# A ten-stage model kernel: the convolution's kernel, the table of keys and the convolution moved or laid out anew

### Which function is being tuned?

```python
h = tok(x, tok_W, tok_b); h = concat([h, txt], axis=1)
h = h + L0_attn(layernorm(h)); h = h + L0_ffn(layernorm(h))
h = h + L1_attn(layernorm(h)); h = h + L1_ffn(layernorm(h))
# L0_attn: the kernel K depends on the weights alone
inv = 1.0 / (g[:, None] - Lam[None, :])
k00, k01 = einsum('hn,ln->hl', C * B, inv), einsum('hn,ln->hl', C * P, inv)
k10, k11 = einsum('n,ln->l', Q * B, inv), einsum('n,ln->l', Q * P, inv)
K = ifft(c * (k00 - k01 * (k10 / (1.0 + k11)))).real
h1 = irfft(rfft(x, n=2 * L) * rfft(K, n=2 * L))[:, :L]      # causal convolution of each channel
# L0_ffn: h2[n] = sum of the top 2 of 8 experts, each w2 (silu(w1 x) * (w3 x))
# L1_attn, per sample
A = sa[:, :, None] + sb[:, None, :] + einsum('bid,bjd->bij', P * wc, P)
itr = einsum('bij,bjd->bid', softmax(A, axis=2), P)
cat = concat([P, itr]); z = tanh(cat @ w1 + b1); r = sigmoid(cat @ w2 + b2); f = sigmoid(cat @ w3 + b3)
return r * P + f * z
# L1_ffn: keys_table and values_table (8 heads x 4096 rows x 64) meet Wq and Wo, weights alone
```

### Which lines change?

- The chain of stage_ssm_kernel, unchanged, now runs at the head of stage_tokens: TensorE and VectorE go through it before their first sample, and the stage of its own is gone. Its loads stand ahead of the others on the queue.
- stage_conv takes four channels at once: four matmuls with 32 output rows each go to four column groups of TensorE's array (tile_position), into one accumulator of 128 rows, which ScalarE copies once (16 copies in place of 64). The order of the loads changes, the results are stored by the hardware queue after their loads, the split of the experts' weights moves to VectorE alone, in two pieces, and xs is no longer cleared here.
- stage_route gets the clearing of xs (12 stores, waited for before the scatters) and all of stage_keys: its loads come in behind the route's, its table matmuls start when the positions are placed, and its copies and stores run while GpSimd issues the scatters.
- stage_pairs divides the exponentials by their sums before they are turned (three scalings on VectorE, the sums from ScalarE's exponential) in place of a reciprocal and a multiplication behind the attention, loads x2T with one broadcast transfer in place of four, moves the last scaling from ScalarE to GpSimd, spreads the roots' steps over four samples, and runs the scores two samples ahead in place of one. The tail lags 12 samples in place of 9.

```diff
# stage_tokens
+            for t, n in ((par, "par"), (cq, "cq"), (tanr, "tanr"), (tanc, "tanc"), (dft, "dft")):
+                sp.dma_start(t[:], d[n]).then_inc(ssm_in, 16)
...
+            sp.wait_ge(kernel_done, 1)
+            sp.dma_start(d["krev"], kr[:]).then_inc(kernel_out, 16)
+            sp.wait_ge(kernel_out, 16)
...
+            pe.wait_ge(made, 1)
+            for c in range(CH):
+                last = nc.tensor.matmul(ps_k[c][:, 0:4 * (C + 1)], V[:, c * CP:(c + 1) * CP],
+                                        R[:].rearrange("p a b c -> p (a b c)"), start=True, stop=True)
+            last.then_inc(sums, 1)
+            pe.wait_ge(spectrum, 1)
+            for c in range(CH):
+                for z in range(2):
+                    last = nc.tensor.matmul(psk[:, 0:TOK], at_roots[:, c, z], dft[:, c, z],
+                                            start=(c, z) == (0, 0), stop=(c, z) == (CH - 1, 1))
+            last.then_inc(turned, 1)
+            pe.wait_ge(kernel_done, 1)
...
+            v.wait_ge(ssm_in, 80)
+            ch.step(nc.vector.memset(kr[:], 0.0))
...
+            v.sem_inc(made, 1)
+            v.wait_ge(sums, 1)
...
+            v.sem_inc(spectrum, 1)
+            v.wait_ge(turned, 1)
+            ch.link(nc.vector.tensor_copy(kr[:, 0:TOK], psk[:, 0:TOK]))
+            v.sem_inc(kernel_done, 1)
             with v.Fori(0, NB // W) as i:
...
# stage_conv
+            for g in range(NL):
+                src = krev[g * PER * SIDE:(g + 1) * PER * SIDE, 0:TOK]
                 src = bass.AP(tensor=src.tensor, offset=src.offset,
-                              ap=[[1, CP], [TOK + CP, G], [1, TOK]])
-                sp.dma_start(toep[:, g * G:(g + 1) * G, :], src).then_inc(toep_in[g], 16)
-            sp.dma_start(w13[:], d["w13_raw"]).then_inc(w_in, 16)
-            sp.wait_ge(cleared, 1)
-            slots = d["xs"].rearrange("(k p r) e -> k p (r e)", k=4, p=128)
-            for k in range(4):
-                sp.dma_start(slots[k], clear[:]).then_inc(filled, 16)
+                              ap=[[1, CP], [TOK + CP, PER * SIDE], [1, TOK]])
+                sp.dma_start(toep[:, g * PER * SIDE:(g + 1) * PER * SIDE, :], src).then_inc(toep_in[g], 16)
+                if g == 0:
+                    sp.dma_start(x[:], d["xn"].rearrange("b p c e -> p b c e")).then_inc(x_in, 16)
+            for j in range(2):
+                sp.dma_start(w13[:, pairs(j)], d["w13_raw"][:, pairs(j)]).then_inc(w_in[j], 16)
+            for g in range(NL):
+                sp.wait_ge(taken, (g + 1) * PER)
+                for k in range(SIDE):
+                    to = d["conv"][:, g * PER * SIDE:(g + 1) * PER * SIDE].rearrange("b (m k) t -> k b m t", k=SIDE)[k]
+                    sp.dma_start(to, y[k * NB:(k + 1) * NB, g * PER:(g + 1) * PER]).then_inc(stored, 16)
...
+            for j in range(2):
+                v.wait_ge(w_in[j], 16)
+                nc.vector.tensor_copy(high[:, pairs(j)], w13[:, pairs(j)]).then_inc(high_ready, 1)
+                v.wait_ge(high_ready, j + 1)
+                nc.vector.tensor_tensor(low[:, pairs(j)], w13[:, pairs(j)], high[:, pairs(j)].bitcast(F32), ALU.subtract)\
                     .then_inc(low_ready, 1)
...
-                    last = nc.tensor.matmul(ps[h % 8][:, 0:TOK - c * CP], x[:, :, c, h],
-                                            toep[:, h, c * CP:TOK], start=c == 0, stop=c == CH - 1)
+                    for k in range(SIDE):
+                        h = r * SIDE + k
+                        last = nc.tensor.matmul(ps[r % BANKS][k * NB:(k + 1) * NB, 0:TOK - c * CP], x[:, :, c, h],
+                                                toep[:, h, c * CP:TOK], start=c == 0, stop=c == CH - 1,
+                                                tile_position=(0, k * NB))
...
+            for r in range(ROUNDS):
+                act.wait_ge(summed, r + 1)
+
+                nc.scalar.activation(y[:, r], ps[r % BANKS][:, 0:TOK][:, ::-1], ACT.Copy).then_inc(taken, 1)
...
# stage_route
+            sp.wait_ge(clear_ready, 1)
+            slots = d["xs"].rearrange("(k p r) e -> k p (r e)", k=CLEARS, p=128)
+            for k in range(CLEARS):
+                sp.dma_start(slots[k], clear[:]).then_inc(cleared, 16)
+            sp.dma_start(wq[:], d["wq_pk"]).then_inc(loaded, 16)
+            sp.dma_start(keys[:], d["pk_keys"]).then_inc(loaded, 16)
+            sp.dma_start(proj[:], d["head_proj"]).then_inc(loaded, 16)
+            for h in range(2):
+                sp.dma_start(raw[:, h], d["tableT"][h]).then_inc(raw_in[h], 16)
...
+            sp.wait_ge(lowered, 3)
+            for j in range(2):
+                sp.dma_start(d["score_w"][:, j * C:(j + 1) * C].rearrange("h c l k -> c h (l k)"),
+                             both_keys[:].bitcast(F32).rearrange("c h l k -> c h (l k)")).then_inc(score_out, 16)
+            for h in range(HEADS):
+                for k in range(2):
+                    sp.wait_ge(taken[k], (h + 1) * QUADS // 2)
+                sp.dma_start(d["table"][h], new[:, h % 2]).then_inc(new_out[h % 2], 16)
+                if h + 2 < HEADS:
+                    sp.dma_start(raw[:, h % 2], d["tableT"][h + 2]).then_inc(raw_in[h % 2], 16)
...
+            pe.wait_ge(scaled, 1)
+            pe.wait_ge(placed, 1)
+            for h in range(HEADS):
+                pe.wait_ge(raw_in[h % 2], h // 2 * 16 + 16)
+                for g in range(QUADS):
+                    at = h * QUADS + g
+                    if at >= 4:
+
+                        pe.wait_ge(taken[at % 2], at // 2 - 1)
+                    for k in range(4):
+                        last = mm(pst[at % 4][:, k * 128:(k + 1) * 128], raw[:, h % 2, 4 * g + k], proj[:, h],
+                                  start=True, stop=True)
+                    last.then_inc(projected, 1)
...
+            take(v, 1, nc.vector.tensor_copy)
 
         @block.gpsimd
         def _(g):
             g.wait_ge(rows_in, 48)
+            g.wait_ge(cleared, CLEARS * 16)
             g.wait_ge(placed, 1)
...
# stage_pairs
+                sp.dma_start(over[0:C, b], d["x2T"][s].unsqueeze(1).broadcast_to((C, 4, TOK)))\
+                    .then_inc(left_in[b], 16)
+                sp.dma_start(xx[C:128, b], d["x2T"][s]).then_inc(left_in[b], 16)
+                sp.dma_start(x[:, b], d["x2"][s]).then_inc(rest_in[b], 16)
...
+            def invert(s):
+                v.wait_ge(ex_ready, s + 1)
+                nc.vector.reciprocal(total[:, s % EX], total[:, s % EX]).then_inc(inverted, 1)
+                v.wait_ge(inverted, s + 1)
+                for c in range(CH):
+                    ins = nc.vector.tensor_scalar(ex[:, s % EX, c], ex[:, s % EX, c], total[:, s % EX, c:c + 1], None,
+                                                  ALU.mult)
+                ins.then_inc(probs_ready, 1)
+
+            def copy_it(s):
                 v.wait_ge(it_done, s + 1)
-                nc.vector.reciprocal(inv[C:128], psI[0:C, it_cols]).then_inc(inverted, 1)
-                v.wait_ge(inverted, s + 1)
-                tt(x_it[C:128, s % IN], psI[C:128, it_cols], inv[C:128], ALU.mult).then_inc(it_ready, 1)
+                nc.vector.tensor_copy(x_it[C:128, s % IN], psI[C:128, it_cols]).then_inc(it_ready, 1)
...
+                    ins = run(ex[:, s % EX, c, :], psA[:, c, 0:TOK], ACT.Exp, bias=low[:, s % 2, c:c + 1],
+                              accum_out=total[:, s % EX, c:c + 1])
...
+            def scale(s):
+                g, k = divmod(s, GROUP)
+                g_.wait_ge(pool_root, (g + 1) * STEPS)
+                g_.wait_ge(x_turned, max(s - 1, 0))
+                for c in range(CH):
+                    ins = ts(x3[:, s % 2, c, :], h[:, s % KEEP_H, c, :], mv[:, g % 4, k, c, 0:1],
+                             root[:, g % 2, k, c:c + 1], ALU.subtract, ALU.mult)
+                ins.then_inc(normed, 1)
...
```

More of the change, by code:

```diff
@@ L190, in stage_tokens @@
         ps_h = [p[:, 0:NIMG] for p in ps]
-        ps_t = [m.ps(f"ps_t{j}", [CP, CH, C]) for j in range(W)]
+        ps_w = [m.ps(f"ps_t{j}", [CP, 512]) for j in range(W)]
+        ps_t = [p[:, 0:CH * C].rearrange("p (c e) -> p c e", e=C) for p in ps_w]
         ps_x = [p[:, NIMG:NIMG + TOK] for p in ps]
@@ L207, in stage_tokens @@
         norm = Norm(nc, m, held, depth=W)
+        par = m.sb("par", [128, 8])
+        cq = m.sb("cq", [128, 2, C + 1])
+        tanr = m.sb("tanr", [128, TOK])
+        tanc = m.sb("tanc", [CP, CH])
+        dft = m.sb("dft", [CP, CH, 2, TOK])
+        g2 = m.sb("g2", [128, 6])
+        den = m.sb("den", [128, TOK])
+        q = m.sb("q", [128, TOK])
+        V = m.sb("V", [128, TOK])
+        dim = m.sb("dim", [128, TOK])
+        R = m.sb("R", [128, 2, 2, C + 1])
+        kk = m.sb("kk", [CP, CH, 2, 2, C + 1])
+        wk = m.sb("wk", [CP, CH, 12])
+        yk = m.sb("yk", [CP, CH, 2, C])
+        at_roots = m.sb("at_roots", [CP, CH, 2, C])
+        kr = m.sb("kr", [C, TOK + CP])
+        ps_k = [p[:, :] for p in ps_w[0:CH]]
+        psk = ps[0]
```

(217 more changed lines are left out.)

291 lines of the change are left out of this document (75 added, 216 removed).

### What does the profiler show before the change?

One profiled execution on the slowest core, in us unless ns is written; L12 is line 12 of the kernel. 1 busy time (PEld: TensorE's weight loads), 2 busy tenths in 40 slices (PEclk: granted clock), 3 DMA queues, 4 the chain that ended last, 5 costly groups with the idle time before them and its releaser, 6 DMA issues.

```text
span 7866.0 us, 117808 instructions
## 1 busy us (share of the span) xinstructions
PE 6804.6 (87%) x28237; PEld 4103.2 (52%) x28237; DVE 5368.1 (68%) x18397; ACT 4397.6 (56%) x8810; POOL 790.4 (10%) x1887
## 2 busy tenths in 40 slices
PE   5622497284999999999999999999999999999998
PEld 4311254163555555555555555555555555555555
DVE  2161254572777777777777777777777777777776
ACT  2120243151666666666666666666666666666665
POOL 2024302520000000000000000000000000000000
PEclk7555798596999999999999999999999999999999
DMA  4522243337111111111111111111111121111111
GB/s 141 138 66 41 84 129 97 75 83 254 47 36 36 50 39 39 38 48 37 39 40 49 39 35 48 39 38 39 50 36 37 39 50 38 39 39 45 39 38 45
DMA packets 375287, 460.03 MB, mean 58 GB/s; under 512 B 156767, under 2 KB 349567, under 8 KB 371664
## 3 DMA queue, kind: packets, MB, share of 16 engines
q1 hardware_dynamic: 353904, 405.41, 20.3%
q0 software_dynamic: 20704, 46.94, 2.0%
HBM read 234.23 MB, written 72.99 MB: 39 GB/s over the span
## 4 chain that ended last, share of the span: by engine, by line
PE 63%; DVE 7%; issue 3%; ACT 2%; DMA 0%; DVEq 0%; SPq 0%; POOL 0%; ACTq 0%; POOLq 0%
PE mem_ps_kv L1997 41%; PE mem_ps_z L1986 11%; PE mem_ps_c L2058 3%; DVE mem_wt L2237 3%; ACT mem_ex L2106 2%; PE mem_ps_c L2043 1%; PE mem_ps_s L2033 1%; DVE mem_ps_s L2260 1%; PE mem_ps_s L2043 1%; PE mem_ps_a L2025 1%; PE mem_ps_c L2050 1%; PE mem_ps_s L2050 1%; PE mem_ps_a L2013 1%; PE mem_ps_a L2012 1%; PE mem_ps_a L2018 1%
## 5 line engine op out<-in xcount | busy, mean ns | idle before, releaser
L1997 PE MATMUL mem_ps_kv<-mem_wt,mem_table 128*128 128x488 f32 x9216 | 4570.3, 577 | 80.7 <-DVE mem_wt L2237 61.9
L2106 ACT ACTIVATE mem_ex<-mem_ps_z,mem_lift 128x488 f32<-128x488 f32 x4608 | 3060.5, 665 | 1336.8 <-PE mem_ps_z L1986 1256.1
L2237 DVE SCALAR_TENSOR_TENSOR mem_wt<-mem_ps_z,mem_ex 128x488 f32<-128x488 f32 x4608 | 3042.9, 662 | 1029.0 <-ACT mem_ex L2106 879.9
L1986 PE MATMUL mem_ps_z<-mem_Zc,mem_pick 128*128 128x488 f32 x4610 | 3104.1, 673 | 28.4 <-issue 16.7
L1997 PEld LDWEIGHTS mem_ps_kv<-mem_wt,mem_table 128*128 128x128 f32 x9216 | 1698.4, 189 | 1086.0 <-DVE mem_wt L2237 544.7
L1986 PEld LDWEIGHTS mem_ps_z<-mem_Zc,mem_pick 128*128 128x128 f32 x4610 | 876.9, 190 | 751.0 <-issue 751.0
L2325 POOL TENSOR_TENSOR mem_cand<-mem_lists 122x64 f32<-122x64 f32 (+4 forms) x725 | 150.1, 241 | 4277.2 <-DVEq L2180 4277.2
L2058 PEld LDWEIGHTS mem_ps_c<-mem_vv,mem_PT 91*91 91x91 f32 x3108 | 294.6, 162 | 122.6 <-issue 122.6
L2058 PE MATMUL mem_ps_c<-mem_vv,mem_PT 91*91 91x64 f32 x3108 | 290.3, 243 | 1.7 <-ACT mem_PT L2127 1.7
L2277 DVE SCALAR_TENSOR_TENSOR mem_acc<-mem_ps_c,mem_sm,mem_acc 91x64 f32<-91x64 f32 x777 | 193.0, 274 | 118.4 <-PE mem_ps_c L2058 116.3
L2122 ACT ACTIVATE mem_pr<-mem_ps_c,mem_mx 91x91 f32<-91x91 f32 (+1 forms) x518 | 187.2, 364 | 130.7 <-DVEq L2267 130.7
(11 more groups left out here) (304 smaller groups left out, 7334.5 us busy)
## 6 DMA issues: line engine op xcount, KB each, us to landing
mem_Zc<-mem_Zh SPq DMA_DIRECT2D x580, 122.0 KB
mem_Zc<-mem_Zl SPq DMA_DIRECT2D x580, 122.0 KB
mem_xc<-x3T_halves SPq DMA_DIRECT2D x518, 136.5 KB
moe_w<-w SPq DMA_DIRECT2D x42, 704.0 KB, 4.0
tok_patches<-in_patches SPq DMA_DIRECT2D x32, 588.0 KB, 5.3
keys_raw<-in_tableT SPq DMA_DIRECT2D x8, 2048.0 KB
table<-keys_new POOLq DMA_DIRECT2D x8, 2048.0 KB
mem_table<-table SPq DMA_DIRECT2D x32, 512.0 KB
```

Source lines behind the costliest of these rows:

```text
L1986: mm(ps_z[(b * NT4 + n) % RING][:, 0:BLK], pick[:, n % NT8], Zc[:, b % 2, n // NT8], start=True, stop=True).then_inc(z_done, 1)
L1997: last = mm(ps_kv[b % 2][:, 0:BLK], table[:, n], wt[:, (b * NT4 + n) % RING], start=n == 0, stop=n == NT4 - 1)
L2106: run(ex[:, k], ps_z[k][:, 0:BLK], ACT.Exp, bias=lift[:, 0:1]).then_inc(ex_ready, 1)
L2237: stt(wt[:, k], ps_z[k][:, 0:BLK], 0.0, ex[:, k], ALU.is_ge, ALU.mult).then_inc(wt_ready, 1)
```

### How fast was the old version?

| what | us |
|---|---|
| time, median of 3 | 7866.61 |
| profiled execution: its own time | 7867.9 |
| profiled execution: span | 7866.0 |
| PE, DVE, ACT, POOL busy | 6804.6, 5368.1, 4397.6, 790.4 |
| last matmul of the tokens stage ends | 173.5 |
| matmuls of stage_ssm_kernel | 205.65 to 222.9 |
| matmuls of stage_conv | 245.97 to 363.4 |
| first matmul of stage_mix, of stage_route | 375.61, 631.10 |
| last matmul of stage_route, first of the experts | 678.4, 889.91 |
| from sample to sample in the middle of stage_pairs | 6.32 |
| of which TensorE idle, waiting for VectorE's sum at line 1550 | 0.81 |
| last matmul of stage_pairs ends | 1766.97 |
| first and last matmul of stage_keys | 1775.80, 1870.4 |
| first instruction of stage_memory's queue engine (line 1901) | 1883.98 |

### What was expected?

Stages wait for one another, so each stage's loss comes off the end, with the memory stage only starting earlier. 113 - 15 + 12 + 40 + 15 = 165 us less gave 7702 us, between 7665 and 7755.

### Did it help?

Faster: a run takes 2.4% less time than it did.

The kernel after takes 7674.44 us (median of 4 runs, 7671.38 to 7680.3), the kernel before 7867.91 us beside it (median of 4); the ratio is 0.9755, with a 95% interval of 0.9738 to 0.9772. That is 193.5 us less. The profiled execution of after took 7680.3 us, the longest of the four, with a span of 7678.5 us.

What follows compares the result with a forecast made beforehand.

Steps and rivals of the forecast that it cites:

- the tables: Between the pairs' last matmul and the memory stage: making the keys' tables fits under the scatters, 113 us less.
- the convolution: Convolution's stage: four channels share TensorE's time in column groups, weight loads don't shrink; the stage shrinks by 40 us.
- the pairs: Pairs' stage: TensorE idles 0.81 of 6.32 us per sample; 15 us less for 32 samples.
- the chain: Chain for the convolution's kernel, at the head: only its stage's barrier, load and store go, 12 us less.
- a give-back of 15 us: Route stage: 2 MB transfers share the DMA engines with the scatters' small packets, and clearing xs precedes them; 15 us lost.
- The other half of the term: Convolution's stage: about 19 MB remain to be moved at some 230 GB/s, about 83 us.
- The way to the other side: Scatters stall behind tables' transfers and VectorE's copies for over twice their 210 us; about 7900 us; slower given 0.02.

### Why was the prediction right, and where its sizes were off?

The prediction was 7702 us, between 7665 and 7755, and 7674.44 us was measured. It held because it priced stages that stand one behind another and asked of each what limits it. All four gains were there: the tables, the convolution, the pairs and the chain. Four sizes were off, and the time came out 28 us below. The convolution (20 us more than was summed) and a give-back of 15 us that was not there pulled one way; the chain (3 us), the pairs (4.5 us) and the stages between (1 us) pulled the other. That the errors partly cancelled is luck; the two large ones alone would have put the time at 7667 us, just inside the range.

**The main cause: the tables under the scatters.** The change multiplies the tables of keys while GpSimd scatters the tokens to the experts, and the stage that did it by itself is gone. The prediction took that whole stage off, 113 us, and 112.7 us were gained between the last matmul of the pairs and the first of the memory stage. With the tables put back into a stage of their own the kernel took 7792.5 us and its memory stage started 113.1 us later. The scatters leave room because GpSimd issues one every 1.26 us, 156 of them in 196 us, and in the kernel before the DMA engines were busy 0.09 meanwhile and the other engines all but idle. The tables' work was over about 90 us before the last scatter.

**The step that failed here: 15 us given back.** The prediction let the 2 MB transfers slow the scatters' small packets. Measured, the scatters took 196.5 us with the tables' traffic and 196.0 us without it, and from the first matmul of the route stage to the first of the experts it was 259.3 us against 258.8. The DMA engines were busy 0.82 for 108 us and VectorE made 32 copies of 128x512 numbers out of PSUM, and an issue still took a median of 945 ns against 942. The scatters' packets took no longer either, by the estimate of 48 ns beside the traffic and 54 ns without. Nothing waits for a single landing: in the kernel's text GpSimd waits for the landings once, at the end, and by then the traffic is gone. How late each one landed the trace of the kernel after does not show. The Trainium skill, DMA: Bandwidth & Descriptors, section SWDGE vs HWDGE vs iDMA, says that each engine has separate queues for descriptors made by GpSimd and by hardware and goes round between them; the trace agrees as far as it shows both queues served in the same 108 us, 7.5% of the DMA engines' time for the one and 74.5% for the other. It does not show the turns.

**The convolution: 40 us predicted, 60.1 us measured.** That column groups run together was read rightly from the experts' matmuls. The prediction then held back because the weight loads, 64.52 us in all, would not shrink. No single load did: the median is 177 ns before and after, as a matmul's is 509 ns. What it left out is that the loads of different column groups overlap too. Their busy time fell to 22.99 us, and TensorE's from 116.85 to 29.83 us, a factor of 3.9 for four groups at the same half clock. With the matmuls one channel at a time again, and all else as after, TensorE took 116.69 us and the kernel 7761.37 us. The Trainium skill, TensorEngine Tiling (Array Packing), section Key Properties, says that different tiles of the array can execute weight loads and matmuls in parallel; by that rule, the trace agrees. The prediction also read the 23.08 us that TensorE waits before its first matmul as a wait for the input x; the row names the matrix read from krev. It mattered little: from the stage's first load to its first matmul it is 19.6 us before and 19.1 us after. The other half of the term, about 19 MB in about 83 us, was right: the stage is 82.2 us long, from its first load to that of the next stage. The prediction had that floor and did not go down to it; 142.4 less 83 would have been 59. The transfers now set the length: the DMA engines are busy 0.83, 0.97 and 0.87 of the stage's three phases, and 5.5 MB more made it 14.7 us longer.

**Clearing the experts' slots elsewhere is part of those 60 us.** The experts' slots are cleared by stores of zeros, 5.5 MB. Before, these ran beside TensorE's 117 us. With TensorE down to 30 us they do not hide: put back into the convolution's stage, they cost 14.7 us there and the kernel takes 7689.1 us. In the route stage the clearing is free, since it ends before the positions are placed: the first scatter starts 52.5 us after the first matmul of the route stage in both kernels, and as much with the clearing taken out of it.

**The chain at the head: 12 us predicted, 8.9 us measured.** The chain that makes the convolution's kernel now runs ahead of the tokens, in their stage. It does delay them: their first matmul starts at 35.01 us in place of 6.78. What the change saves is only the edges of a stage. The wait for the tokens' stores and the barrier behind them, 11 us from GpSimd's last issue to the next stage's first load, is still there; it now stands ahead of the convolution. With the chain in a stage of its own again the convolution's first load came 8.5 us later and the kernel took 7693.45 us; 10 of these 19 us do not show in the starts of the stages and stay open.

**The pairs: 15 us predicted, 10.5 us measured.** TensorE's wait of 0.81 us in each sample for VectorE is gone, and TensorE is busy 97.9% of the time in place of 87.1%, so it sets the pace now: 5.92 us for a sample late in the stage, where it was 6.32. Part was given back at the end: from the end of the last attention matmul to that of the last matmul of the stage it is 26 us in place of 20. There the tail lags 12 samples in place of 9, and scaling a sample takes GpSimd 3 times 578 ns where ScalarE took 3 times 438 ns; in the trace TensorE's waits among the last matmuls end with that scaling. No run takes any of the pairs' changes back, so how much each is worth is not shown.

**The way to the other side** was that the scatters would stall behind the tables' transfers and VectorE's copies for more than twice their 210 us. Nothing of it was seen: GpSimd's issue set their pace with the traffic and without it.

### What carries over to other kernels?

When a stage is a long row of GpSimd-issued scatters, look at what issues them and not at what they move: here one issue every 1.26 us left the DMA engines 91% free, and a 113 us stage without dependences on it went underneath for about 0.5 us. When a change speeds up one engine in a stage, work out the stage's other floors and go down to the highest one; here it was the transfers, and what used to hide beside TensorE (the clearing, 15 us) had to leave as well. Price a transfer by the rate that the same transfer reached in a trace, not by the mean rate of the stage that it joins: the clearing moved at 406 GB/s before and at 403 to 430 when put back, while the stage's mean rate of 231 GB/s had made 24 us of what took 15.
